# Three-layer attention stack on one Trainium2 core: two small units of the first attention moved to another PSUM bank, its side units spread over the slots, and a copy written as a maximum

## The chip, the cores and the metric

The kernel runs on one core of one Trainium2 chip. The metric is the device time of one execution in microseconds (us), the median of several runs.

## The reference

Four layers follow one another on `x` (4 batches of 256 tokens, 256 channels) with a context of 4 x 512 tokens. The change touches layer 0 and one instruction of layers 1 and 2.

```python
# layer 0: 16 heads of 16 channels; keys and values from the context and from x itself
h = jnp.concatenate([x, latents], axis=1)                # 512 + 256 tokens
q = (latents @ q_w + q_b).reshape(b, k_len, NH, DH)
kv = (h @ kv_w + kv_b).reshape(b, p + k_len, NH, DH, 2)
attn = jnp.einsum('bkhd,bnhd->bhkn', q, kmat) / DH       # masked, then softmax
attn_out = jnp.einsum('bhkn,bnhd->bkhd', attn, v).reshape(b, k_len, H)
attn_out = attn_out @ out_w + out_b + residual           # then rmsnorm and an MLP
# layers 1 and 2: a recurrence over 256 tokens with 32 heads of 8 x 8 states
a = k_t[:, :, :, None] * v_t[:, :, None, :]
out = jnp.einsum('bhk,bhkd->bhd', r_t, u * a + s)
s = a + w_t[:, :, :, None] * s
```

Layer 3 is two cross attentions over the context and an MLP.

## The kernel before

**Layer 0** (`perceiver()` of each engine) works on "quads": four heads of one batch, 16 quads `q` in all, four to a batch. The order of the work is written out by hand as a row of slots, `FIRST_SLOT` to `LAST_SLOT` (-40 to 202). All engines walk the same slots, each issuing its own part of a slot in the order of its loop. Quad `q` owns the slots 12q to 12q+11. What a TensorE slot holds:

- `column_scores(t)` (L694): one matmul of scores, keys by queries, into bank 4 or 5. ScalarE's `exp(t)` (L1560) reads it. The first one of a quad waits until the quad's row maxima have arrived by DMA (`ld_max`).
- `row_scores(n)` (L678, L681), in every even slot: two matmuls, or four half ones, into a pair of banks. VectorE's `row_max(n)` (L1186, L1188) reduces them. Six of these make a quad's maxima, and after the sixth, in the slots that are 2 modulo 12, a small maximum joins them (L1193).
- `by_values(c)` (L708), in odd slots: four matmuls that add into columns 0 to 255 of bank 6. Those of the first two key tiles of a quad come together, in slot 12q+7; the last one of quad q comes in slot 12q+15.
- at most one side unit, `side(k)`, from the list of `side_units()`. The units of the next batch are made while the present one is attended:
  - "C" (four to a batch, L633, L636): projections of keys and queries. ScalarE rounds the result (L1541), VectorE then takes the rest (`low`, L1164). 
  - "V" (three, L641): values, evicted by ScalarE (L1548).
  - "RK" and "RQ" (eight each, L648 to L650, L654 and L655): rows of keys and queries spread for the scores. RK is evicted by ScalarE (L1544), RQ by three instructions of VectorE (`latent_rows`, L1172, L1175).
  - "M" (one to a quad, L659): the row maxima transposed. ScalarE copies them (L1553), and two DMAs of SyncE's queue (`max_rows`, L494) write them into the queries as an extra row.
  - "B" (one to a quad, L662): sums of the weights spread over channels, from the values that ScalarE copied out of bank 6 (`values_out`, L1566). VectorE takes the reciprocal (L1200), GpSimd multiplies (L1857, L1859).

Slots of batch b count from 48(b-1). The first 17 units of the list (those ahead of slot -8) take the banks 4 to 7 in turn. All later ones, M and B among them, use bank 7 alone: each waits, on TensorE, until the unit ahead of it has been evicted. TensorE works in order, so what it waits for in `side` holds the scores behind it.

SyncE's queue walks a fixed list too: for each batch b `max_rows(4b+1)`, `max_rows(4b+2)`, then a wait for unit V 2 of batch b+1 and the load of the tokens of batch b+2 (`load_tokens`, L476 and L477, 512 and 256 KB; only for b = 0 and 1), then `max_rows(4b+3)` and `max_rows(4b+4)`.

**Layers 1 and 2** scan the state in 64 steps (`rwkv_step`). VectorE puts the initial state into the first column of a tile (L1231), multiplies keys and values into the rest (L1233) and scans along the tokens (L1241). GpSimd multiplies the scanned state (L1885), TensorE sums it.

Of the kernel before, what the change touches and what calls it, by code (L numbers as in the profile page):

```python
# [12 lines left out]
ALU = mybir.AluOpType  # L13
ACT = mybir.ActivationFunctionType
# [30 lines left out]
def side_units():  # L45

    out = []
    for b in range(B):
        at = 48 * (b - 1)
        out += [(at + 9 + k, "C", b, k) for k in range(4)]  # L50
        out += [(at + 21 + k, "V", b, k) for k in range(3)]
        for g in range(HP0):
            slot = at + 13 + 12 * (g // 2) + 4 * (g % 2)
            out += [(slot, "RK", b, g), (slot + 2, "RQ", b, g)]
    for q in range(QUADS):
        out += [(12 * q - 6, "M", q, 0), (12 * q + 20, "B", q, 0)]
    return sorted(out)


SIDE = side_units()  # L60
SIDE_AT = {x[0]: k for k, x in enumerate(SIDE)}
PLACE = {x[1:]: k for k, x in enumerate(SIDE)}
N_EARLY = sum(x[0] < -8 for x in SIDE)

BY_ACT = ("RK", "V", "M")
DONE = []
# [94 lines left out]
def build(nc, d, out, stop=9):  # L161
# [305 lines left out]
    with block:  # L467
# [108 lines left out]
        def _(pe):  # L576
# [35 lines left out]
            def perceiver():  # L612
                def side(k):

                    _, kind, b, i = SIDE[k]
                    before = k - (4 if k < N_EARLY else 1)
                    if k == N_EARLY:

                        before = max(j for j in range(k) if j % 4 == 3)
                    if before >= 0:  # L620
                        who, count = DONE[before]
                        pe.wait_ge(side_done[who], count)
                    bank = PS[:, 4 + k % 4 if k < N_EARLY else 7, :]
                    if kind == "C":
                        ct, late = i // 2, i % 2
                        if i == 0:
                            pe.wait_ge(ld_kw, 16)
                            pe.wait_ge(ld_h0, 32 * (b + 1))
                        if i == 1:
                            pe.wait_ge(ld_qw, 16)  # L630
                        cols = slice(TC, KEYS0) if late else slice(0, TC)
                        for c in range(CT):
                            ins = mm(bank[:, 0:T if late else TC], KW[:, c, ct * P:(ct + 1) * P], HTOK[:, c, cols], start=c == 0, stop=c == CT - 1)  # L633
                        if late:
                            for c in range(CT):
                                ins = mm(bank[:, T:2 * T], QW[:, c, ct * P:(ct + 1) * P], HTOK[:, c, cols], start=c == 0, stop=c == CT - 1)  # L636
                    elif kind == "V":
                        pe.wait_ge(ld_l0, 32)
                        for kt in (2 * i, 2 * i + 1):
                            for c in range(CT):  # L640
                                ins = mm(bank[:, (kt % 2) * E:(kt % 2 + 1) * E], HTOK[:, c, kt * P:(kt + 1) * P], VW[:, c, :],  # L641
                                         start=c == 0, stop=c == CT - 1)
                    elif kind == "RK":
                        ct, j = i // 4, i % 4
                        pe.wait_ge(side_done["dve"], DONE[PLACE["C", b, 2 * ct + 1]][1])
                        pe.wait_ge(p_pick, 1)
                        pe.wait_ge(p_mask, 1)
                        mm(bank, PICK_KH[:, j], KQ[0][:, ct, 0:TC], start=True, stop=False)  # L648
                        mm(bank, PICK_KL[:, j], KQ[1][:, ct, 0:TC], start=False, stop=False)
                        ins = mm(bank, MASK_ROWS_R, MASKB[:, b * TC:(b + 1) * TC], start=False, stop=True)  # L650
                    elif kind == "RQ":
                        ct, j = i // 4, i % 4
                        for at, cols, high, low in ((0, slice(TC, KEYS0), PICK_KH, PICK_KL), (T, slice(KEYS0, KEYS0 + T), PICK_QH, PICK_QL)):
                            mm(bank[:, at:at + T], high[:, j], KQ[0][:, ct, cols], start=True, stop=False)  # L654
                            ins = mm(bank[:, at:at + T], low[:, j], KQ[1][:, ct, cols], start=False, stop=True)  # L655
                    elif kind == "M":
                        pe.wait_ge(ld_const, N_CONST)
                        pe.wait_ge(p_mm, b + 1)
                        ins = pe.transpose(bank[0:8, 0:P], MXC[b % 2], IDENT)  # L659
                    else:  # L660
                        pe.wait_ge(p_ave, b + 1)
                        ins = mm(bank[:, 0:T], SUM0, AVE[b % 2], start=True, stop=True)  # L662
                    ins.then_inc(p_side, 1)

                def row_scores(n):
# [18 lines left out]
                def column_scores(t):  # L684
                    q, kt, r = t // 12, t % 12 // 2, t % 2
                    g = 2 * (q % 4) + r
                    if t % 12 == 0:
                        pe.wait_ge(ld_max, 32 * (q + 1))
                    if t == 0:
                        for who in ("act", "dve"):  # L690
                            pe.wait_ge(side_done[who], max(c for w, c in DONE[:N_EARLY] if w == who))
                    if t >= 2:
                        pe.wait_ge(p_exp, t - 1)
                    mm(PS[:, 4 + t % 2, :].rearrange("p (h n) -> p h n", h=2), KS[:, g, kt * P:(kt + 1) * P], QS[:, :, g, :],  # L694
                       start=True, stop=True).then_inc(p_st, 1)

                def by_values(c):
                    q, kt = c // 6, c % 6
                    b, m = q // 4, q % 4
                    if kt == 0:  # L700
                        if m == 0:
                            pe.wait_ge(side_done["act"], DONE[PLACE["V", b, 2]][1])
                        if q:
                            pe.wait_ge(p_ave, q)
                    pe.wait_ge(p_exp, 2 * c + 2)
                    for j in range(4):
                        head = 4 * m + j
# [4 lines left out]
                for t in range(FIRST_SLOT, LAST_SLOT):  # L712
# [6 lines left out]
                    if not odd and 0 <= c < 6 * QUADS and c % KT0:  # L719

                        for k in range(c - (c % KT0 == 1), c + 1):
                            by_values(k)
                    if t in SIDE_AT:
                        side(SIDE_AT[t])
                pe.wait_ge(ld_l0, 32)
                pe.wait_ge(p_mx, 24 * B)
                for i in range(NT):
# [371 lines left out]
        def _(dve):  # L1099
# [45 lines left out]
            def perceiver():  # L1145
# [11 lines left out]
                def low(k):  # L1157
                    _, _, b, i = SIDE[k]
                    ct, late = i // 2, i % 2
                    dve.wait_ge(p_high, 4 * b + i + 1)  # L1160
                    bank = PS[:, 4 + k % 4 if k < N_EARLY else 7, :]
# [6 lines left out]
                def latent_rows(k):  # L1168
                    g = SIDE[k][3]
                    dve.wait_ge(p_side, k + 1)  # L1170
                    bank = PS[:, 4 + k % 4 if k < N_EARLY else 7, :]
# [23 lines left out]
                def reciprocal(k):  # L1195
                    q = SIDE[k][2]
                    dve.wait_ge(p_side, k + 1)
                    if q >= 2:
                        dve.wait_ge(p_at, q - 1)
                    dve.reciprocal(RCP[q % 2], PS[:, 7, 0:T]).then_inc(p_side_dve, 1)  # L1200

                for t in range(FIRST_SLOT, LAST_SLOT):
                    n, odd = divmod(t + S_AHEAD, 2)
                    if not odd and 0 <= n < 24 * B:
                        row_max(n)
                    if t in SIDE_AT:
                        k = SIDE_AT[t]
# [16 lines left out]
            def rwkv_step(r, h, place):  # L1224
# [3 lines left out]
                H, (ct, j) = HALVES[h], divmod(it, S8)  # L1228
                AE, SE = H.AE[it % 2], H.SE[it % 2]
                if not odd:  # L1230
                    chain.link(dve.tensor_copy(AE[:, :, 0], S0[:, ct, j, H.batches]))  # L1231
                    dve.wait_ge(r_rep[h], STEPS * r + it + 1)
                    dve.tensor_tensor(AE[:, :, 1:TX], by_batch(half_bank(h, 2 + it % 2)), by_batch(H.KC[:, ct, :]), ALU.mult).then_inc(r_ae[h], 1)  # L1233
                    return
# [268 lines left out]
        def _(act):  # L1503
# [26 lines left out]
            def perceiver():  # L1530
                act.wait_ge(ld_first, N_FIRST)

                def side(k):
                    _, kind, b, i = SIDE[k]
                    act.wait_ge(p_side, k + 1)
                    bank = PS[:, 4 + k % 4 if k < N_EARLY else 7, :]
                    if kind == "C":
                        ct, late = i // 2, i % 2
                        parts = ((TC, 0, T, "k_b"), (KEYS0, T, T, "q_b")) if late else ((0, 0, TC, "k_b"),)
# [10 lines left out]
                    elif kind == "M":  # L1550
                        if b >= 2:
                            act.wait_ge(ld_max, 32 * (b - 1))
                        A(MT[b % 2], bank[0:8, 0:P], ACT.Copy, scale=-1.0).then_inc(p_side_act, 1)  # L1553

                def exp(t):
                    c, r = divmod(t, 2)
# [9 lines left out]
                    A(AVE[q % 2], PS[:, 6, 0:T], ACT.Copy).then_inc(p_ave, 1)  # L1566

                for t in range(FIRST_SLOT, LAST_SLOT):
                    if 0 <= t < T_END:
                        exp(t)  # L1570
                    if t in SIDE_AT and SIDE[SIDE_AT[t]][1] in ("C", "RK", "V", "M"):
                        side(SIDE_AT[t])
                    q, left = divmod(t - 16, 12)
                    if left == 0 and 0 <= q < QUADS:
                        values_out(q)
                norm(0, True, "post_w", None, lambda ct, half: XN0[:, ct, half * HALF:(half + 1) * HALF])
                mlp(0, HID0, "l0_b1", ACT.Gelu_apprx_tanh)

# [506 lines left out]
```

## Time and profile before

| what | us |
| --- | --- |
| median of 3 runs (2055.59 to 2058.45) | 2056.11 |
| the profiled execution, its own time | 2050.8 |
| its span, first to last instruction | 2048.8 |
| TensorE (PE) busy | 1841.7 (90%) |
| VectorE (DVE) busy | 1402.1 (68%) |
| ScalarE (ACT) busy | 945.2 (46%) |
| GpSimd (POOL) busy | 529.3 (26%) |

The span is one execution. Busy time is summed over the span for each engine; the weight loads of TensorE (PEld) overlap its matmuls. In a row of the waits, the engine and line named first stood idle until the one behind the arrow had finished. In a row of the timeline, the idle time ahead of the instruction and what ended it stand in brackets. The mean granted clock of TensorE over the span is 0.957 of full speed.

### The profile page before, as it was taken

The numbers are of one execution on the slowest core, as the hardware profiler recorded it, in microseconds if no ns is written. First come the engines' busy times: TensorE is split into PE (matmuls) and PEld (weight loads), VectorE is DVE, ScalarE is ACT, GpSimd is POOL, SyncE is SP. The second block draws the span as 40 slices with busy tenths as digits, with TensorE's granted clock in tenths as the row PEclk, the third lists the DMA queues.
The fourth block names the chain that finished last, engine by engine and source line by source line (L and its number), as shares of the span: only waits on it lengthen the run. The fifth ranks groups of instructions, "written<-read, shape, count | busy, mean of one in ns | idle before, by whom it ended". The sixth has DMA issues, their size and how long they took to land.

```text
span 2048.8 us, 30887 instructions
## 1 busy us (share of the span) xinstructions
PE 1841.7 (90%) x10128; PEld 1386.4 (68%) x10128; DVE 1402.1 (68%) x3122; ACT 945.2 (46%) x2039; POOL 529.3 (26%) x960
## 2 busy tenths in 40 slices
PE   7888898988887886699999999996999999999979
PEld 4545455633443443488888988885888889888856
DVE  7566574048967685568778888775688778877740
ACT  2444454231323233445555555553455555555531
POOL 3000001002311231133344343422243433434210
PEclk9999999998999997799999999997999999999979
DMA  3000002020200010100000000000000000000010
GB/s 136 16 1 17 1 2 103 1 102 0 74 9 0 0 52 32 31 9 22 14 21 10 18 21 13 10 14 19 9 22 14 21 8 21 18 15 10 1 42 21
DMA packets 18505, 48.40 MB, mean 24 GB/s; under 512 B 2292, under 2 KB 8823, under 8 KB 16631
## 3 DMA queue, kind: packets, MB, share of 16 engines
q1 hardware_dynamic: 18424, 47.34, 7.1%
q8 instruction: 48, 0.79, 0.2%
q14 instruction: 33, 0.27, 0.0%
HBM read 46.22 MB, written 1.05 MB: 23 GB/s over the span
## 4 chain that ended last, share of the span: by engine, by line
PE 50%; DVE 6%; issue 3%; ACT 3%; DVEq 0%; ACTq 0%
PE psum L960 40%; PE psum L997 5%; PE psum L600 1%; PE psum L608 1%; ACT arena L1700 1%; DVE a_probs_low L1450 1%; DVE small L1399 1%; PE psum L917 1%; PE psum L1061 1%; DVE x_by_token L1424 0%; DVE arena L1132 0%; PE psum L587 0%; PE psum L1062 0%; DVE small L1411 0%; DVE small L1409 0%
## 5 line engine op out<-in xcount | busy, mean ns | idle before, releaser
L1794 POOL TENSOR_TENSOR arena<-arena,small 128x32 f32<-128x32 f32 x256 | 61.3, 239 | 706.1 <-DVE small L1411 706.1
L1700 ACT ACTIVATE arena<-psum,small 128x512 f32<-128x512 f32 x256 | 175.6, 686 | 133.9 <-DVE small L1405 131.3
L960 PE MATMUL psum<-a_probs_high,a_values_high 128*128 128x256 f32 x512 | 147.5, 288 | 34.4 <-issue 19.5
L1450 DVE TENSOR_TENSOR a_probs_low<-psum,a_probs_high 128x512 fp32r<-128x512 f32 x256 | 176.3, 689 | 1.6 <-ACT a_probs_high L1724 1.6
L1399 DVE TENSOR_REDUCE small<-psum 128x1 f32<-128x512 f32 x256 | 174.4, 681 | 3.7 <-PE psum L960 3.7
L1795 POOL TENSOR_SCALAR arena<-arena,small 128x480 f32<-128x480 f32 x256 | 170.9, 667 | 0.0
L1691 ACT ACTIVATE a_keys_high<-psum,arena 128x512 fp32r<-128x512 f32 x128 | 88.2, 689 | 162.6 <-PE psum L960 162.6
L997 PE MATMUL psum<-selections,arena 128*128 128x128 f32 x1024 | 156.5, 277 | 0.0
L1885 POOL TENSOR_TENSOR arena<-arena 128x512 f32<-128x512 f32 x64 | 80.1, 1253 | 285.8 <-DVE arena L1241 218.6
L1724 ACT ACTIVATE a_probs_high<-psum 128x512 fp32r<-128x512 f32 x256 | 151.7, 592 | 3.2 <-PE psum L997 1.6
L960 PE MATMUL psum<-a_value_weights_high,ctx_high 128*128 128x256 f32 x512 | 145.3, 284 | 0.3 <-DVE a_queries_low L1380 0.2
L960 PE MATMUL psum<-a_probs_high,a_values_low 128*128 128x256 f32 x512 | 144.4, 282 | 0.0
L960 PE MATMUL psum<-a_probs_low,a_values_high 128*128 128x256 f32 x512 | 144.2, 282 | 0.0
L960 PE MATMUL psum<-a_value_weights_high,ctx_low 128*128 128x256 f32 x512 | 143.6, 281 | 0.0
L960 PE MATMUL psum<-a_value_weights_low,ctx_high 128*128 128x256 f32 x512 | 143.5, 280 | 0.0
L1560 ACT ACTIVATE arena<-psum 128x512 f32<-128x512 f32 x192 | 112.9, 597 | 65.2 <-PE psum L694 62.8
L1689 ACT ACTIVATE a_values_high<-psum 128x512 fp32r<-128x512 f32 x128 | 76.6, 598 | 137.2 <-PE psum L960 137.2
L997 PEld LDWEIGHTS psum<-selections,arena 128*128 128x128 f32 x1024 | 124.8, 143 | 13.5 <-issue 0.4
L1380 DVE SCALAR_TENSOR_TENSOR a_keys_low<-psum,arena,a_keys_high 128x512 fp32r<-128x512 f32 x128 | 95.9, 749 | 46.5 <-ACT a_keys_high L1691 46.2
L960 PEld LDWEIGHTS psum<-a_probs_high,a_values_high 128*128 128x128 f32 x512 | 96.6, 189 | 45.7 <-issue 43.6
L1417 DVE TENSOR_TENSOR a_heads_low<-psum,a_heads_high 128x256 fp32r<-128x256 f32 x128 | 54.4, 425 | 86.9 <-ACT a_heads_high L1705 86.9
L960 PE MATMUL psum<-ctx_high,a_weights_high 128*128 128x512 f32 x256 | 103.0, 402 | 11.1 <-DVE a_rows_low L1369 11.1
(258 smaller groups left out, 4998.0 us busy)
## 6 DMA issues: line engine op xcount, KB each, us to landing
arena<-in_wp SPq DMA_DIRECT2D x32, 257.0 KB, 2.7
arena<-in_w SPq DMA_DIRECT2D x4, 1024.0 KB, 5.9
ctx_by_channel<-in_wqt SPq DMA_DIRECT2D x2, 2048.0 KB, 11.5
ctx_by_channel<-in_wof SPq DMA_DIRECT2D x2, 2048.0 KB, 8.2
arena<-in_wo SPq DMA_DIRECT2D x32, 128.0 KB, 2.0
arena<-in_wv SPq DMA_DIRECT2D x16, 256.0 KB, 2.8
rwkv_weights<-in_rw SPq DMA_DIRECT2D x1, 3040.0 KB, 10.1
arena<-in_rw SPq DMA_DIRECT2D x1, 3040.0 KB, 10.1
```

The costliest lines, as they stand in the source:

```text
L960: ins = mm(out, x[u], y[v], start=k == 0 and j == 0, stop=k == len(lhsTs) - 1 and j == len(PARTS) - 1)
L997: ins = pe.transpose(PS[:, T_BANKS[n % 2], k * P:(k + 1) * P], P3[:, n % 4, k * P:(k + 1) * P], IDENT)
L1380: ins = dve.scalar_tensor_tensor(dst, bank, WB[p][:, WHICH[what]:WHICH[what] + 1], high.bitcast(F32), ALU.add, ALU.subtract)
L1399: dve.tensor_reduce(small(0, n, p), PS[:, n % 2, :], AX.X, ALU.max).then_inc(a_mx, 1)
L1450: dve.tensor_tensor(PT3[n // 2 % 2][1][:, :, cols], PS[:, T_BANKS[n % 2], :].rearrange("p (k n) -> p k n", k=KT3), PT3[n // 2 % 2][0][:, : ...
L1560: A(PT0[c % 4][:, r, :], PS[:, 4 + t % 2, :], ACT.Exp, scale=1.0 / D0).then_inc(p_exp, 1)
L1689: ins = A(dst, bank.rearrange("p (k n) -> p k n", k=2), ACT.Copy)
L1691: ins = A(dst, bank, ACT.Identity, bias=WB[p][:, WHICH[what]:WHICH[what] + 1])
L1700: A(P3[:, n % 4, :], PS[:, n % 2, :], ACT.Exp, bias=small(1, n, p), scale=SCALE3, accum_out=small(2, n, p)).then_inc(a_exp, 1)
L1724: A(PT3[n // 2 % 2][0][:, :, (n % 2) * P:(n % 2 + 1) * P], PS[:, T_BANKS[n % 2], :].rearrange("p (k n) -> p k n", k=KT3), ACT.Copy).then_i ...
L1795: pool.tensor_scalar(row[:, LEAD:], row[:, LEAD:], rec, 1.0, ALU.mult, ALU.mult).then_inc(a_p, 1)
L1885: pool.tensor_tensor(by_batch(H.RS[it % 2]), H.SE[it % 2][:, :, 0:T], by_batch(H.RC[:, ct, :]), ALU.mult).then_inc(r_rs[h], 1)
```

## The change

Seven edits, all in the order and place of work in layer 0 but the last:

1. The units C of batches 1 to 3 go from the slots 9, 10, 11, 12 of their batch to -3, -1, 9, 11, and the units V from 21, 22, 23 to 21, 23, 33 (for batch 0, too).
2. M goes from slot 12q-6 to 12q-8, B of quad q from 12q+20 to 12q+17. B there shares a slot with an RK and comes ahead of it.
3. M and B leave bank 7 and its ring. M writes columns 256 to 383 of bank 6, B columns 256 to 511. C, V, RK and RQ keep the ring.
4. Waits of TensorE: M of quad b waits for `values_out` of quad b-2 (and the first M for a unit of bank 6), B of quad b for ScalarE's copy of M of quad b+2, and the first `by_values` of a quad for VectorE's reciprocal of the quad ahead.
5. ScalarE's `values_out` comes ahead of `exp` in its slot instead of behind the side unit.
6. A slot may hold several side units.
7. In the recurrence, the copy of the initial column becomes a maximum of the column with itself.

```diff
-        out += [(at + 9 + k, "C", b, k) for k in range(4)]
-        out += [(at + 21 + k, "V", b, k) for k in range(3)]
+        out += [(at + slot, "C", b, k) for k, slot in enumerate((9, 10, 11, 12) if b == 0 else (-3, -1, 9, 11))]
+        out += [(at + slot, "V", b, k) for k, slot in enumerate((21, 23, 33))]
...
-        out += [(12 * q - 6, "M", q, 0), (12 * q + 20, "B", q, 0)]
+        out += [(12 * q - 8, "M", q, 0), (12 * q + 17, "B", q, 0)]
...
+RING = [k for k, x in enumerate(SIDE) if x[1] not in ("M", "B")]
+IN_RING = {k: n for n, k in enumerate(RING)}
+N_EARLY = sum(SIDE[k][0] < -8 for k in RING)
+SIDE_BANK = {k: 4 + n % 4 if n < N_EARLY else 7 for k, n in IN_RING.items()}
...
-                    before = k - (4 if k < N_EARLY else 1)
...
+                    if k in IN_RING:
+                        n = IN_RING[k]
+                        before = n - (4 if n < N_EARLY else 1)
...
                     elif kind == "M":
                         pe.wait_ge(ld_const, N_CONST)
                         pe.wait_ge(p_mm, b + 1)
-                        ins = pe.transpose(bank[0:8, 0:P], MXC[b % 2], IDENT)
+                        if b == 0:
...
+                        elif b >= 2:
+                            pe.wait_ge(p_ave, b - 1)
+                        ins = pe.transpose(PS[0:8, 6, T:T + P], MXC[b % 2], IDENT)
                     else:
                         pe.wait_ge(p_ave, b + 1)
-                        ins = mm(bank[:, 0:T], SUM0, AVE[b % 2], start=True, stop=True)
+                        if b + 2 < QUADS:
+                            pe.wait_ge(side_done["act"], DONE[PLACE["M", b + 2, 0]][1])
+                        ins = mm(PS[:, 6, T:2 * T], SUM0, AVE[b % 2], start=True, stop=True)
...
                         if q:
-                            pe.wait_ge(p_ave, q)
+                            pe.wait_ge(side_done["dve"], DONE[PLACE["B", q - 1, 0]][1])
+                        else:
+                            pe.wait_ge(side_done["act"], DONE[PLACE["M", 1, 0]][1])
...
-                dve.reciprocal(RCP[q % 2], PS[:, 7, 0:T]).then_inc(p_side_dve, 1)
+                dve.reciprocal(RCP[q % 2], PS[:, 6, T:2 * T]).then_inc(p_side_dve, 1)
...
-                    chain.link(dve.tensor_copy(AE[:, :, 0], S0[:, ct, j, H.batches]))
+                    chain.link(dve.tensor_tensor(AE[:, :, 0], S0[:, ct, j, H.batches], S0[:, ct, j, H.batches], ALU.max))
...
                 for t in range(FIRST_SLOT, LAST_SLOT):
-                    if 0 <= t < T_END:
-                        exp(t)
...
                     q, left = divmod(t - 16, 12)
                     if left == 0 and 0 <= q < QUADS:
                         values_out(q)
+                    if 0 <= t < T_END:
+                        exp(t)
```

## Rows read from the trace of the kernel before

**Rows 1.** Windows: busy us of each engine while layer 0 is attended (granted clock next to last).

```profile
core 0: us, PE busy (x) PEld busy (x) DVE busy (x) ACT busy (x) POOL busy (x), PEclk, DMA share, GB/s
41.00:333.00 292.00, 254.00 (x1563) 143.33 (x1563) 180.43 (x218) 144.52 (x276) 17.36 (x29) 0.99 0.05 17
```

**Rows 2.** Waits of TensorE, 41 to 333 us: total us, times, longest.

```profile
PE psum L662 <- DVE p_queries L1175: 9.2, 12, 0.8
PE psum L633 <- DVE p_compact_low L1164: 8.3, 9, 1.0
PE psum L648 <- DVE p_queries L1175: 7.7, 13, 1.2
PE psum L641 <- DVE arena L1200: 4.3, 3, 1.4
PE psum L648 <- DVE p_compact_low L1164: 3.1, 3, 1.0
PE psum L633 <- DVE arena L1200: 2.9, 2, 1.4
```

**Rows 3.** Timeline of TensorE, a quad without C and V, slots 99 to 104.

```profile
210.07 0.39 PE L694 MATMUL psum<-p_queries,p_keys 128*128 128x512 f32 x1
210.40 0.64 PE L708 MATMUL psum<-arena 128*32 128x256 f32 x8
210.97 0.39 PE L654 MATMUL psum<-p_compact_high,p_pick 128*128 128x256 f32 x1
...
211.55 0.39 PE L694 MATMUL psum<-p_queries,p_keys 128*128 128x512 f32 x1
...
213.18 0.50 PE L648 MATMUL psum<-p_compact_high,p_pick 128*128 128x512 f32 x1 [0.55 <-DVE p_queries L1175]
...
215.11 0.27 PE L659 MATMUL psum<-selections,arena 128*8 128x128 f32 x1
...
218.76 0.70 PE L662 MATMUL psum<-arena 128*128 128x256 f32 x2 [0.77 <-DVE p_queries L1175]
```

**Rows 4.** Timeline of all engines: VectorE between two slots, and what TensorE waits for.

```profile
134.36 0.48 DVE L1172 TENSOR_SCALAR p_keys<-psum,channel_vectors 128x256 fp32r<-128x256 f32 x1 [0.84 <-PE psum L655]
...
135.76 1.23 DVE L1188 TENSOR_REDUCE arena<-psum 128x4 f32<-128x1024 f32 x1
...
136.91 1.75 DVE L1200 RECIPROCAL arena<-psum 128x256 f32<-128x256 f32 x1
...
138.71 3.55 PE L633 MATMUL psum<-rwkv_weights,arena 128*128 128x512 f32 x4 [1.43 <-DVE arena L1200]
```

**Rows 5.** The same timeline: ScalarE's exponential and its copy of the maxima.

```profile
129.01 0.60 ACT L1560 ACTIVATE arena<-psum 128x512 f32<-128x512 f32 x1 [0.88 <-PE psum L694]
...
132.46 0.26 ACT L1553 ACTIVATE p_max_rows<-psum 8x128 fp32r<-8x128 f32 x1
```

**Rows 6.** TensorE's clock behind that wait, and a unit C at full clock.

```profile
140.00:142.00 2.00, 2.00 (x4) 0.73 (x3) 0.00 (x0) 0.00 (x0) 0.04 (x1) 0.53 0.00 0
```

```profile
221.68 1.98 PE L633 MATMUL psum<-rwkv_weights,arena 128*128 128x512 f32 x4 [1.43 <-DVE arena L1200]
```

**Rows 7.** Timeline and DMA issues: the token load behind the last V, and the first maxima.

```profile
90.98 1.99 PE L641 MATMUL psum<-arena,rwkv_weights 128*128 128x256 f32 x8
...
93.66 0.61 SPq L477 DMA_DIRECT2D rwkv_weights<-in_xT  x1
```

```profile
rwkv_weights<-in_xT SPq DMA_DIRECT2D x1, 256.0 KB, 4.4
```

```profile
41.04 1.38 SPq L494 DMA_DIRECT2D p_queries<-p_max_rows  x2
```

```profile
43.50 0.49 PE L694 MATMUL psum<-p_queries,p_keys 128*128 128x512 f32 x1 [0.75 <-DMA p_queries<-p_max_rows]
```

**Rows 8.** The copy of the initial column: all 64, and one beside GpSimd.

```profile
L1231 DVE COPY arena<-start_states x64: 135/146/1060, 461.8 to 777.6; 128x2 f32<-128x2 f32 x64
```

```profile
488.13 1.48 POOL L1885 TENSOR_TENSOR arena<-arena 128x512 f32<-128x512 f32 x1 [6.32 <-PE psum L866]
...
488.57 1.06 DVE L1231 COPY arena<-start_states 128x2 f32<-128x2 f32 x1
```

More of the change, by code:

```diff
@@ L55, in side_units @@
     for q in range(QUADS):
-        out += [(12 * q - 6, "M", q, 0), (12 * q + 20, "B", q, 0)]
+        out += [(12 * q - 8, "M", q, 0), (12 * q + 17, "B", q, 0)]
     return sorted(out)
 SIDE = side_units()
-SIDE_AT = {x[0]: k for k, x in enumerate(SIDE)}
+SIDE_AT = {}
+for _k, _x in enumerate(SIDE):
+    SIDE_AT.setdefault(_x[0], []).append(_k)
 PLACE = {x[1:]: k for k, x in enumerate(SIDE)}
-N_EARLY = sum(x[0] < -8 for x in SIDE)
+RING = [k for k, x in enumerate(SIDE) if x[1] not in ("M", "B")]
+IN_RING = {k: n for n, k in enumerate(RING)}
+N_EARLY = sum(SIDE[k][0] < -8 for k in RING)
+SIDE_BANK = {k: 4 + n % 4 if n < N_EARLY else 7 for k, n in IN_RING.items()}
 BY_ACT = ("RK", "V", "M")
@@ L615, in side @@
                     _, kind, b, i = SIDE[k]
-                    before = k - (4 if k < N_EARLY else 1)
[L617 to L623, printed above, removed]
+                    if k in IN_RING:
+                        n = IN_RING[k]
+                        before = n - (4 if n < N_EARLY else 1)
+                        if n == N_EARLY:
+                            before = max(m for m in range(n) if m % 4 == 3)
+                        if before >= 0:
+                            who, count = DONE[RING[before]]
+                            pe.wait_ge(side_done[who], count)
+                        bank = PS[:, SIDE_BANK[k], :]
                     if kind == "C":
@@ L658, in side @@
                         pe.wait_ge(p_mm, b + 1)
-                        ins = pe.transpose(bank[0:8, 0:P], MXC[b % 2], IDENT)
+                        if b == 0:
+                            who, count = DONE[RING[max(m for m in range(N_EARLY) if m % 4 == 2)]]
+                            pe.wait_ge(side_done[who], count)
+                        elif b >= 2:
+                            pe.wait_ge(p_ave, b - 1)
+                        ins = pe.transpose(PS[0:8, 6, T:T + P], MXC[b % 2], IDENT)
                     else:
                         pe.wait_ge(p_ave, b + 1)
-                        ins = mm(bank[:, 0:T], SUM0, AVE[b % 2], start=True, stop=True)
+                        if b + 2 < QUADS:
+                            pe.wait_ge(side_done["act"], DONE[PLACE["M", b + 2, 0]][1])
+                        ins = mm(PS[:, 6, T:2 * T], SUM0, AVE[b % 2], start=True, stop=True)
                     ins.then_inc(p_side, 1)
@@ L690, in column_scores @@
                         for who in ("act", "dve"):
-                            pe.wait_ge(side_done[who], max(c for w, c in DONE[:N_EARLY] if w == who))
+                            pe.wait_ge(side_done[who], max(DONE[k][1] for k in RING[:N_EARLY] if DONE[k][0] == who))
                     if t >= 2:
@@ L722, in perceiver @@
                             by_values(k)
-                    if t in SIDE_AT:
-                        side(SIDE_AT[t])
+                    for k in SIDE_AT.get(t, ()):
+                        side(k)
                 pe.wait_ge(ld_l0, 32)
@@ L1160, in low @@
                     dve.wait_ge(p_high, 4 * b + i + 1)
-                    bank = PS[:, 4 + k % 4 if k < N_EARLY else 7, :]
+                    bank = PS[:, SIDE_BANK[k], :]
                     parts = ((TC, 0, T, "k_b"), (KEYS0, T, T, "q_b")) if late else ((0, 0, TC, "k_b"),)
@@ L1170, in latent_rows @@
                     dve.wait_ge(p_side, k + 1)
-                    bank = PS[:, 4 + k % 4 if k < N_EARLY else 7, :]
+                    bank = PS[:, SIDE_BANK[k], :]
                     dve.tensor_scalar(KS[:, g, TC:KEYS0], bank[:, 0:T], cv("k_one"), None, ALU.add)
@@ L1205, in perceiver @@
                         row_max(n)
-                    if t in SIDE_AT:
-                        k = SIDE_AT[t]
+                    for k in SIDE_AT.get(t, ()):
                         if SIDE[k][1] == "C":
@@ L1535, in side @@
                     act.wait_ge(p_side, k + 1)
-                    bank = PS[:, 4 + k % 4 if k < N_EARLY else 7, :]
+                    bank = PS[:, SIDE_BANK.get(k, 6), :]
                     if kind == "C":
@@ L1552, in side @@
                             act.wait_ge(ld_max, 32 * (b - 1))
-                        A(MT[b % 2], bank[0:8, 0:P], ACT.Copy, scale=-1.0).then_inc(p_side_act, 1)
+                        A(MT[b % 2], bank[0:8, T:T + P], ACT.Copy, scale=-1.0).then_inc(p_side_act, 1)
                 def exp(t):
@@ L1568, in perceiver @@
                 for t in range(FIRST_SLOT, LAST_SLOT):
-                    if 0 <= t < T_END:
-                        exp(t)
-                    if t in SIDE_AT and SIDE[SIDE_AT[t]][1] in ("C", "RK", "V", "M"):
-                        side(SIDE_AT[t])
                     q, left = divmod(t - 16, 12)
@@ L1575, in perceiver @@
                         values_out(q)
+                    if 0 <= t < T_END:
+                        exp(t)
+                    for k in SIDE_AT.get(t, ()):
+                        if SIDE[k][1] in ("C", "RK", "V", "M"):
+                            side(k)
                 norm(0, True, "post_w", None, lambda ct, half: XN0[:, ct, half * HALF:(half + 1) * HALF])
```

## The prediction

> **What bounds the kernel now.** I read the windows first, to see what the stage that the change touches is short of: from 41 to 333 us TensorE is busy 254 us of 292, VectorE 180 and ScalarE 145 [rows 1]. TensorE is the bound, and the 38 us in which it stands are the most that a new order of units can win there. The waits of TensorE say whose they are [rows 2]: 35.5 us belong to side units that wait for the unit ahead of them in bank 7. They are B behind an RQ one slot earlier (9.2, 12 times), C behind C one slot earlier (8.3, 9 times), RK behind an RQ (7.7, 13 times) or behind the last C (3.1, 3 times), and V or C behind a reciprocal one slot earlier (4.3 and 2.9, 5 times). The timeline of a quad gives the price of each piece of a slot [rows 3], that of VectorE the order in which it serves them [rows 4]. Last I looked at SyncE's queue, since the change moves units that its waits name [rows 7], and at the clock: behind a wait of 1.43 us it ran at 0.53 of full speed, about the lower of its two levels (1.2 of 2.4 GHz) [rows 6].
>
> **What goes.** M and B leave the ring, C and V stand two slots apart, and no reciprocal lies in bank 7. If all six kinds of waits went, that is 35.5 us. The slow clock goes with them: the C behind the reciprocal took 3.55 us [rows 4] against 1.98 for the same unit after an equal wait at full clock [rows 6], so 1.6 us. The windows have this twice behind reciprocals, of five such waits; I take 3.2 us. Together 38.7.
>
> **What comes, a quad's slots 3 to 7.** From the start of the column scores of slot 3 = 0, with starts from [rows 3]: `by_values` at 0.33, RQ at 0.90, column scores of slot 4 at 1.48. From there to the point at which RK could issue (211.55 to 213.18 less the wait of 0.55) are 1.08 us with two column scores and one row score. So M falls at about 2.2, and B is due at about 2.6.
> - **M** waits for `values_out` of two quads earlier, which ScalarE now does ahead of the exponential of slot 4: started at about 1.0, when the last `by_values` ends (0.33 + 0.64), and no longer than an exponential (0.60, [rows 5]), it is done before 2.2. It also waits for the joined row maxima, which have two slots instead of four: the reduction takes 1.23 [rows 4] and fits; should VectorE be late, M waits up to 1.2. I cost it at nothing.
> - **B** waits for ScalarE's copy of M: M at 2.2 + 0.27 [rows 3], ScalarE's exponential of slot 4 ends at about 2.5, the copy takes 0.26 [rows 5], so B starts at 2.85 and TensorE stands 0.2, in 14 quads: 2.8 us. B's own work is old, 0.35. Bounds: 0 and 0.6 a quad, an exponential.
> - **RK** behind B comes at 3.2. The latent rows of RQ, at 1.6 + 1.40 (134.36 to 135.76, [rows 4]), are ready at 3.0, so the old wait of 0.55 is covered, barely.
> - **`by_values` of the next quad**, in slot 7, now waits for the reciprocal. On TensorE: RK, column, row until 3.2 + 1.93 (213.18 to 215.11) = 5.1, column scores, 5.4. On VectorE, in its order: latent rows until 3.0, the row maximum of slot 4 (1.23) until 4.25, the reciprocal (1.75) until 6.0. So TensorE stands 0.6 in some 12 quads: 7.2 us. Behind it stand everything of slot 7 and the scores of slot 8. Bounds: 0 where VectorE is early, 1.8 where another row maximum stands in front. I take the counted 0.6. In the last three quads no RK and RQ lie between, so TensorE arrives sooner than the reciprocal by some 1.2: 3.6 us.
> - **C** now has a column score and a `by_values` more between it and the next unit, 0.9 us (0.33 + 0.57), against waits of 0.92 (8.3 / 9) and 1.03 (3.1 / 3). Row maxima can stand in front of VectorE's part; I take 0.3 for each of the ten units behind slot 0: 3.0 us, between 0 and 9.
> New waits together: 16.6 us.
>
> **The early slots.** Two C of batch 1 (1.98 for one, [rows 6]) move ahead of slot 0, one V of batch 0 (1.99, [rows 7]) moves later, to where the row maxima of VectorE set the pace. The C leave the main stretch but lengthen this one on VectorE; I take nothing, within 3 us either way.
>
> **SyncE's queue.** This is the cost that the order doesn't show at first sight. The third V now runs in slot 48b+33, and the maxima of quad 4b+3, made in slot 48b+28, are queued behind the wait for it and behind the tokens. Their column scores stand at slot 48b+36. Before, V was through at 48b+23 and M came at 48b+30. From the start of V: SyncE issues the second token load at 2.68 (93.66 less 90.98), it lands 4.4 later, at 7.1 [rows 7]. The maxima are issued behind it at 3.3; alone they would land 2.46 later (41.04 to 43.50), at 5.75, in the same queue behind the tokens not before 7.1. TensorE, after V (1.99, its tail beside the next issue, so some 1.65), 1.08 and 0.9 for the slots 34 and 35, wants them at 3.6. So it stands 3.5 us, at least 2.1, and for 5 if the landing is late. Nothing else runs then, since the exponentials have no more scores. It happens for b = 0 and 1. Both waits are longer than those that halved the clock: 1.6 us each on top (0 at best). Together 10.2 us. I take the queued landing because both go through the one queue.
>
> **The maximum.** The copy takes 0.146 us at the median, the longest 1.06 [rows 8]. That one began 0.44 into a GpSimd product and ended when it did, at 489.6: it was held. The timeline has five above 0.4; with the longest's excess of 0.91 each, 4.6 us. No row shows a maximum of this size: it gains at most these 4.6, and loses at most some 2 if each of 64 takes 0.03 more. I take nothing. The Trainium skill, SBUF — State Buffer, section "Who interferes with whom", says that a VectorE instruction with two SBUF inputs contends with a GpSimd instruction that reads SBUF, as a copy in a two-port mode does, the later one blocking; by that rule the maximum, both inputs in SBUF, is held just as long and the gain is 0, whereas a maximum that never meets GpSimd would give the 4.6. The held copy agrees with the rule's half on copies.
>
> **Sum.** 38.7 - 16.6 - 10.2 = 11.9 us less. Against the profiled execution (2050.8, of which 2.0 lie outside the span) that is 2038.9; the median of the runs shown is 5.3 above it, so 2044.2. What follows layer 0 depends on its end and moves with it.
>
> **The rivals.**
> - *The queue costs nothing:* the maxima reach the queries ahead of the tokens' bulk, or TensorE comes to slot 36 later than I count. For it: they are 2 KB, and TensorE waits elsewhere in between. Against: 2.1 us of lateness even alone. Then 22.1 us less, 2034.
> - *Slower, by the reciprocal:* VectorE comes to it one row maximum later than counted, because the latent rows start late. Each quad then waits 1.8 in place of 0.6, 12 x 1.23 = 14.8, and in two quads of five the clock halves, 12 x 0.4 x 1.6 = 7.7: 11.9 - 22.5 = 10.6 slower, 2066.7. It decides once the wait passes 1.6 (0.6 + 11.9 / 12). For it: VectorE is busy without a break from slot 2 to slot 7. Against: B is ready at 3.6, ahead of VectorE's turn at 4.25.
> - *Only moved:* the waits of C stay whole (9 instead of 3) and the queue costs 5 + 1.6 twice (13.2). Then 11.9 - 6 - 3 = 2.9 less, 2053, and with the early stretch at its worst, none.
> - *The maximum frees VectorE:* 4.6 more, 2039.6. Against it stands the rule above; for it, only that the copies are held at all.
>
> **How the numbers follow.** The forecast has 0.52, the free queue 0.18, the slow reciprocal 0.10, only moved 0.12, the freed maximum 0.08. A measurement of this kernel can tell 0.2%, 4.1 us, from no change. Faster by more than that are the forecast nearly whole (its own range, by the bounds of the reciprocal and the queue, is 2036 to 2052), the free queue, the freed maximum and a little of the moved: 0.78. Within it is most of the moved and the rim of the forecast: 0.13. Slower is the slow reciprocal: 0.09. The range 2032 to 2057 leaves out the slow reciprocal and the rim of the free queue.
>
> **What would show it.** Right: the six waits of [rows 2] are gone or under 0.5 each; a new wait of L708 for the reciprocal L1200 of about 0.6 appears some 12 times; two waits of L694 for the DMA of the maxima of about 3.5, with a half clock behind them; layer 0 ends some 12 us earlier, and nothing else moves. Wrong: no wait on that DMA (the queue), L708 waiting over 1.6 (the reciprocal), the C still waiting near 1 us, or the recurrence shorter by more than 2 us.

## The result, and the profile after

The changed kernel takes 2037.9 us (median of 4 runs, 2034.8 to 2039.2) against 2057.0 for the kernel before (4 runs beside it): ratio 0.9914, with a 95% interval of 0.9898 to 0.9929, which is 14.6 to 21.0 us less. The forecast was 2044, with 2032 to 2057 as its range. The profiled execution's span is 2032.8 us against 2048.8.

The waits of TensorE from 38 to 333 us in the changed kernel (total us, times, longest), to be held against [rows 2]. Lines have moved: `column_scores` is L711 now, `by_values` L728, B L679, C L641 and L644, V L649, RK L656, the latent rows L1195, the reciprocal L1220, ScalarE's copy of M L1572.

```profile
PE psum L711 <- DMA p_queries<-p_max_rows: 7.5, 2, 3.8
PE psum L728 <- DVE arena L1220: 7.3, 12, 1.4
PE psum L679 <- ACT p_max_rows L1572: 3.0, 14, 0.2
PE psum L656 <- DVE p_compact_low L1184: 2.7, 6, 0.9
PE psum L641 <- DVE p_queries L1195: 1.7, 1, 1.7
PE psum L728 <- issue: 1.5, 3, 0.5
PE psum L641 <- DVE p_compact_low L1184: 1.1, 1, 1.1
PE psum L656 <- DVE p_queries L1195: 0.7, 1, 0.7
```

Of the six kinds of wait that were to go, B behind an RQ and both behind reciprocals are gone. C behind C is one wait of 1.1 in the early slots (those ahead of slot 0), RK behind an RQ one of 0.7. RK behind a C has 2.7 us left, and a C behind an RQ waits 1.7 in the early slots, which is new. In their place stand the DMA of the maxima, the reciprocal in front of `by_values`, and M's copy in front of B.

The timeline of TensorE in the changed kernel, first the plain stretch that answers to [rows 3]:

```profile
262.58 0.28 PE L674 MATMUL psum<-selections,arena 128*8 128x128 f32 x1
262.61 0.48 PE L711 MATMUL psum<-p_queries,p_keys 128*128 128x512 f32 x1
263.30 0.67 PE L679 MATMUL psum<-arena 128*128 128x256 f32 x2 [0.21 <-ACT p_max_rows L1572]
263.62 0.58 PE L656 MATMUL psum<-p_compact_high,p_pick 128*128 128x512 f32 x1
...
266.43 1.07 PE L728 MATMUL psum<-arena 128*32 128x256 f32 x16 [0.46 <-DVE arena L1220]
...
277.07 0.28 PE L674 MATMUL psum<-selections,arena 128*8 128x128 f32 x1
```

B waits 0.21, RK follows it at once, `by_values` waits 0.46. From M to M a quad without C and V takes 14.49 us (262.58 to 277.07); before, the same took 15.40 (from the line below, of the kernel before, to the M at 215.11 in [rows 3]).

```profile
199.71 0.27 PE L659 MATMUL psum<-selections,arena 128*8 128x128 f32 x1
```

The same quad's VectorE in the changed kernel: latent rows, row maximum, reciprocal, without a break, in the order that the sum was made from.

```profile
262.09 0.48 DVE L1192 TENSOR_SCALAR p_keys<-psum,channel_vectors 128x256 fp32r<-128x256 f32 x1
262.49 0.97 DVE L1195 TENSOR_SCALAR p_queries<-psum,channel_vectors 64x256 fp32r<-64x256 f32 x2
263.49 1.23 DVE L1206 TENSOR_REDUCE arena<-psum 128x2 f32<-128x1024 f32 x1
264.63 1.75 DVE L1220 RECIPROCAL arena<-psum 128x256 f32<-128x256 f32 x1
```

Then the place where the maxima come late, in the changed kernel, SyncE's queue first:

```profile
97.67 0.61 SPq L482 DMA_DIRECT2D rwkv_weights<-in_ctxT  x1
98.32 0.61 SPq L483 DMA_DIRECT2D rwkv_weights<-in_xT  x1
98.98 1.31 SPq L500 DMA_DIRECT2D p_queries<-p_max_rows  x2
```

```profile
88.59 0.27 PE L674 MATMUL psum<-selections,arena 128*8 128x128 f32 x1
...
102.82 0.80 PE L711 MATMUL psum<-p_queries,p_keys 128*128 128x512 f32 x1 [3.69 <-DMA p_queries<-p_max_rows]
...
112.49 0.27 PE L674 MATMUL psum<-selections,arena 128*8 128x128 f32 x1
```

The tokens are issued when the third V is through, the maxima behind them, and column scores that were due at 99.1 start at 102.82. What follows runs at half clock: the window from 104 to 112 has a granted clock of 0.51, the lower level. (In rows of this kind, [rows 1] too, the granted clock is the third number from the end; the DMA share and GB/s follow it.)

```profile
104.00:112.00 8.00, 8.00 (x33) 4.09 (x32) 2.63 (x4) 3.11 (x6) 0.00 (x0) 0.51 0.01 2
```

To see where the time went by stages, I took from each trace the start of the output projection (the end of layer 0's attention) and of the first and last scan of the recurrence. Stages in which nothing changed show how much an execution varies by itself.

| us | before | after |
| --- | --- | --- |
| start to output projection | 334.8 | 320.3 |
| projection to first scan | 128.8 | 126.9 |
| first to last scan | 316.5 | 316.5 |
| from there to the last row that GpSimd scales in layer 3 | 1179.5 | 1178.9 |
| rest | 89.2 | 90.2 |

So 14.5 us lie in layer 0's attention, where they were expected. "Projection to first scan" holds the same code in all kernels of this study and takes 126.9 to 129.5 us in them, so its 1.9 can't be put down to the change.

### The profile page after: what moved, and what is told of

The parts are those of the page before. It is cut to its first block, busy times and chain, and to the rows that moved or that the text cites. A ratio compares the mean times of both kernels' runs of the same rounds, so it can differ in the third digit from the quotient of the medians.

```text
span 2032.8 us, 30885 instructions
## 1 busy us (share of the span) xinstructions
PE 1836.6 (90%) x10128; PEld 1387.4 (68%) x10128; DVE 1398.5 (69%) x3122; ACT 947.3 (47%) x2039; POOL 530.8 (26%) x960
## 3 DMA queue, kind: packets, MB, share of 16 engines
HBM read 46.22 MB, written 1.05 MB: 23 GB/s over the span
## 4 chain that ended last, share of the span: by engine, by line
PE 51%; DVE 6%; issue 3%; ACT 3%; DVEq 0%; ACTq 0%
PE psum L980 40%; PE psum L1017 5%; PE psum L606 1%; PE psum L614 1%; ACT arena L1720 1%; DVE a_probs_low L1469 1%; DVE small L1418 1%; PE psum L937 1%; PE psum L1081 1%; DVE x_by_token L1443 0%; DVE arena L1152 0%; PE psum L1104 0%; PE psum L593 0%; PE psum L1082 0%; DVE small L1430 0%
## 5 line engine op out<-in xcount | busy, mean ns | idle before, releaser
L980 PE MATMUL psum<-a_probs_high,a_values_high 128*128 128x256 f32 x512 | 146.9, 287 | 36.5 <-issue 21.7
L980 PE MATMUL psum<-ctx_high,a_weights_high 128*128 128x512 f32 x256 | 102.8, 401 | 11.1 <-DVE a_rows_low L1388 11.1
## 6 DMA issues: line engine op xcount, KB each, us to landing
ctx_by_channel<-in_wqt SPq DMA_DIRECT2D x2, 2048.0 KB, 11.3
```

Of the source, the lines that this page charges most:

```text
L980: ins = mm(out, x[u], y[v], start=k == 0 and j == 0, stop=k == len(lhsTs) - 1 and j == len(PARTS) - 1)
```

## The experiments

All were timed against the kernel before; ratios are to it, with 95% intervals. On this scale the changed kernel stands at 0.9914. Beside each ratio stands when the output projection starts in its profile: the end of layer 0's attention in one execution. The run a1_copy, whose layer 0 is that of the changed kernel, repeats it, 320.3 again. But two things in such a time need not come from the edit: how late the first M comes, and how long the granted clock was at its lower level in layer 0. From the traces (the clock in windows of 0.1 us, from 28 us to the projection):

| run | projection starts | first M | clock low, us |
| --- | --- | --- | --- |
| before | 334.8 | 40.4 | 10.5 |
| changed | 320.3 | 36.5 | 20.8 |
| a1_copy | 320.3 | 36.4 | 20.7 |
| a2_queue | 303.9 | 35.4 | 0 |
| b3_maxima_first | 307.5 | 37.2 | 0 |
| a3_spacing | 347.5 | 38.4 | 27.8 |
| a4_bank | 319.5 | 40.7 | 10.5 |
| b1_rcp_first | 314.9 | 36.6 | 14.0 |
| b2_both | 303.5 | 36.9 | 3.5 |
| b4_late_c | 308.3 | 36.1 | 6.9 |

The changed kernel, a1_copy, a2_queue, b1, b2 and b3 run the same work up to the first M, which still differs by 1.8 us among them.

**a1_copy: the maximum undone.**

```diff
-chain.link(dve.tensor_tensor(AE[:, :, 0], S0[:, ct, j, H.batches], S0[:, ct, j, H.batches], ALU.max))
+chain.link(dve.tensor_copy(AE[:, :, 0], S0[:, ct, j, H.batches]))
```

> The changed kernel with one edit undone: the initial column of the recurrence is a copy again. My theory: the maximum does nothing, because it is held by GpSimd's products as the copy is; the profiles already show 64 maxima at a median of 142 ns, the longest 1056, against 146 and 1060 for the copies. Then the time is that of the changed kernel, about 2037.9 us, within 2 us. Rival: the maximum brought part of the 7 us by which the change did better than forecast; then this run is 3 to 5 us slower than the changed kernel, about 2042.

Measured: 2036.9 us, ratio 0.9912 (0.9897 to 0.9927); first to last scan 316.4 against 316.5. The maximum does nothing that can be measured. The instruction's rows, of the changed kernel and of a1_copy (count: minimum/median/maximum ns):

```profile
L1250 DVE TENSOR_TENSOR arena<-start_states x64: 129/142/1056, 445.5 to 761.2; 128x2 f32<-128x2 f32 x64
```

```profile
L1250 DVE COPY arena<-start_states x64: 134/145/1064, 445.5 to 761.2; 128x2 f32<-128x2 f32 x64
```

The longest are the same, and at the same place; in the changed kernel:

```profile
471.78 1.47 POOL L1905 TENSOR_TENSOR arena<-arena 128x512 f32<-128x512 f32 x1 [6.33 <-PE psum L886]
...
472.22 1.05 DVE L1250 TENSOR_TENSOR arena<-start_states 128x2 f32<-128x2 f32 x1
```

The maximum begins 0.44 into GpSimd's product and ends with it at 473.3, as the copy of [rows 8] did. The Trainium skill, SBUF — State Buffer, section "Who interferes with whom", says that a VectorE instruction with two SBUF inputs contends with a GpSimd instruction that reads SBUF; the trace agrees, with 1.05 us for two columns.

**a2_queue: the maxima ahead of the token load.**

```diff
                 max_rows(4 * b + 2)
+                max_rows(4 * b + 3)
                 if b + 2 < B:
                     sp.wait_ge(p_side, PLACE["V", b + 1, 2] + 1)
                     load_tokens(b + 2)
-                max_rows(4 * b + 3)
```

> The changed kernel with SyncE's queue in another order: the maxima of quad 4b+3 are taken ahead of the wait for the third V and of the token load. My theory: the two waits of TensorE for the DMA of the maxima (7.5 us in the changed kernel's profile) go, and with them the two stretches of half clock behind them, which lasted some 9 us each and cost about 3.8 us each (9.7 us from slot 36 to M, where the same slots of another quad take 5.9). So 15 us faster than the changed kernel, about 2023. Rival: the clock falls there anyway, for another cause; then only the 7.5 us go, about 2030. Second rival: the next transfer, the tokens, is late instead, and nothing is gained.

Measured: 2022.8 us, ratio 0.9849 (0.9836 to 0.9862), projection at 303.9. The quad that took from M to M 23.9 us (88.59 to 112.49) takes 16.2 here, at full clock throughout:

```profile
87.43 0.28 PE L674 MATMUL psum<-selections,arena 128*8 128x128 f32 x1
...
103.66 0.28 PE L674 MATMUL psum<-selections,arena 128*8 128x128 f32 x1
```

```profile
94.00:104.00 10.00, 10.00 (x66) 5.95 (x64) 6.33 (x8) 6.08 (x12) 0.00 (x0) 1.00 0.27 80
```

So one late transfer cost 7.7 us, of which 3.7 are the wait that the profile shows and 4.0 the half clock behind it; the other one cost 7.5 (23.8 against 16.2). The first theory holds; both rivals fall.

**b3_maxima_first: the maxima behind the wait for V, ahead of the load.**

```diff
                 if b + 2 < B:
                     sp.wait_ge(p_side, PLACE["V", b + 1, 2] + 1)
+                max_rows(4 * b + 3)
+                if b + 2 < B:
                     load_tokens(b + 2)
-                max_rows(4 * b + 3)
```

> The changed kernel in which the maxima of quad 4b+3 still stand behind the wait for the third V, but ahead of the token load. It tells the two halves of the lateness apart. My theory: most of it is the load in front (two issues of 0.65 us and a landing behind 768 KB); the wait for V alone leaves the maxima landing some 4.5 us after V's start, against 3.6 wanted, so about 0.9 us of wait twice, and no half clock behind so short a wait. So about 2025. Rival: the wait for V is the cause and the load only follows; then the waits stay over 2 us each, the clock halves, and the time is above 2031.

Measured: 2025.4 us, ratio 0.9847 (0.9824 to 0.9870), projection at 307.5. The waits for the DMA are 0.8 each, and behind them the clock stays at 1.00 (window 100 to 110):

```profile
PE psum L712 <- DMA p_queries<-p_max_rows: 1.6, 2, 0.8
```

```profile
100.00:110.00 10.00, 8.97 (x47) 5.07 (x47) 6.93 (x9) 5.96 (x12) 0.00 (x0) 1.00 0.27 81
```

So the load in front makes 2.9 of the 3.7 us, and with it the half clock. The two quads are 0.9 us longer each than in a2_queue; the rest of the 3.6 between the two projections is the first M, 1.8 later.

**a3_spacing: only C and V moved, from the kernel before.**

```diff
-        out += [(at + 9 + k, "C", b, k) for k in range(4)]
-        out += [(at + 21 + k, "V", b, k) for k in range(3)]
+        out += [(at + slot, "C", b, k) for k, slot in enumerate((9, 10, 11, 12) if b == 0 else (-3, -1, 9, 11))]
+        out += [(at + slot, "V", b, k) for k, slot in enumerate((21, 23, 33))]
```

> The kernel before with only C and V moved to the new slots; M and B stay in bank 7's ring at their old slots. My theory: the waits of C (8.3 + 3.1 us) fall to about 3, but SyncE's queue now has the maxima behind the token load, 7.5 us of waits and 7.6 of clock, and the third V stands one slot behind a B and waits 1.4 for its reciprocal. So 3 to 8 us slower than the kernel before, about 2062. Rival: the spacing of C and V is the better part of the gain; then 8 to 15 us faster than before, about 2045.

Measured: 2065.1 us, ratio 1.0048 (1.0033 to 1.0064), projection at 347.5, 12.7 us later than before. The direction is the theory's, the size is larger. With B still at 12q+20, one slot ahead of an odd one, more of the moved V and C stand right behind a reciprocal:

```profile
PE psum L641 <- DVE arena L1200: 8.5, 6, 1.4
PE psum L648 <- DVE p_queries L1175: 7.6, 13, 1.2
PE psum L694 <- DMA p_queries<-p_max_rows: 7.6, 2, 3.8
PE psum L633 <- DVE arena L1200: 5.7, 4, 1.4
```

Ten waits of 1.4 instead of the five of [rows 2]: I had added one kind, the third V, and missed the C. The clock was low for 27.8 us, in five stretches, against 10.5 us in three before, and no experiment parts its share from that of the waits.

**a4_bank: only M and B moved.** The changed kernel with C and V at their old slots.

```diff
-        out += [(at + slot, "C", b, k) for k, slot in enumerate((9, 10, 11, 12) if b == 0 else (-3, -1, 9, 11))]
-        out += [(at + slot, "V", b, k) for k, slot in enumerate((21, 23, 33))]
+        out += [(at + 9 + k, "C", b, k) for k in range(4)]
+        out += [(at + 21 + k, "V", b, k) for k in range(3)]
```

> The changed kernel with C and V at their old slots: only M and B move, to bank 6 and to their new slots, with the new waits and ScalarE's new order. My theory: the waits behind B and in front of it go (9.2, 7.7, 4.3, 2.9 us, and the clock behind two of them, 3.2), the new ones (3.0 for M's copy, 7.3 for the reciprocal, some 3 in the last quads) come, the waits of C stay (11.4), and no maxima are late. So 13 to 18 us faster than the kernel before, about 2041. Rival: bank 6 alone gains little because the reciprocal only takes the place of the ring; then within 5 us of the kernel before, about 2055.

Measured: 2035.7 us, ratio 0.9904 (0.9889 to 0.9920), projection at 319.5. The whole gain of the change is here, in the total and in layer 0. The waits of C are as before, the others as in the changed kernel:

```profile
PE psum L641 <- DVE p_compact_low L1184: 8.3, 9, 1.0
PE psum L728 <- DVE arena L1220: 7.4, 12, 1.4
PE psum L656 <- DVE p_compact_low L1184: 3.1, 3, 1.0
```

Held against a2_queue (303.9), moving C and V is worth 15.6 us in these two executions, once M and B are out of the ring and the maxima come in time. Of this an estimated 4.6 are the 10.5 us of low clock that a4_bank's execution has in the early slots and a2_queue's has not (priced as in the quad above, 4.0 us for the 9.1 from 102.8 to 111.9); by the ratios, 0.9904 and 0.9849, it is 11.3. Held against the changed kernel (320.3) it is worth nothing, since the late maxima take it all back.

**b1_rcp_first: the reciprocal ahead of the row maximum.** VectorE skips `row_max` of slot 12q+16 and does it behind the reciprocal of slot 12q+17.

```diff
-                    if not odd and 0 <= n < 24 * B:
+                    if not odd and 0 <= n < 24 * B and not (t >= 16 and t % 12 == 4):
                         row_max(n)
...
                             reciprocal(k)
+                    n, odd = divmod(t - 1 + S_AHEAD, 2)
+                    if t - 1 >= 16 and (t - 1) % 12 == 4 and not odd and 0 <= n < 24 * B:
+                        row_max(n)
```

> The changed kernel with one swap on VectorE: the reciprocal of B is taken ahead of the row maximum of the slot before it (12q+16), not behind it. My theory: the wait of the next quad's first by_values (7.3 us in the changed kernel, 0.46 in each of nine quads) is that row maximum, 1.23 us, standing in front of the reciprocal; with the swap B's result at 3.6 is taken at once and ready at 5.4, when by_values is due. So the wait falls to about 3 (the last three quads, where no row maximum stands in front, keep theirs), and the kernel is 4 to 5 us faster than the changed one, about 2032.5. Rival: the row scores, whose banks come free 1.75 us later, wait instead, and the time stays at 2037.

Measured: 2034.5 us, ratio 0.9898 (0.9877 to 0.9919), projection at 314.9. The wait behaves as expected, 3.3 in three places, so it was the row maximum in front of it. But a new one comes two slots on, where VectorE now reaches the latent rows later and V and C stand behind them:

```profile
PE psum L728 <- DVE arena L1220: 3.3, 3, 1.4
...
PE psum L649 <- DVE p_queries L1195: 1.8, 6, 0.3
PE psum L641 <- DVE p_queries L1195: 1.1, 4, 0.3
```

The waits of `by_values` (7.3, and 1.5 that the trace lays to "issue") became 3.3, and the new ones add 2.9. The intervals of this run and of the changed kernel overlap. The projection starts 5.4 us earlier, but only half of that is the swap. In the first quad with late maxima TensorE waits as long as in the changed kernel (3.65 against 3.69), yet the clock is low only from 101.9 to 105.5 instead of from 101.5 to 111.9, and the quad takes 21.1 us instead of 23.9:

```profile
102.00:105.00 3.00, 2.55 (x12) 1.36 (x12) 0.87 (x1) 1.04 (x2) 0.00 (x0) 0.50 0.01 2
106.00:110.00 4.00, 4.00 (x25) 2.41 (x24) 2.33 (x5) 2.85 (x6) 0.00 (x0) 1.00 0.00 0
```

The other quads, from the second M to the last, are together 2.7 us shorter. That is what the swap brought in this execution, against 4 to 5 expected.

**b2_both: that swap and the queue's order of a2_queue together.**

> The changed kernel with the swap of the reciprocal and the maxima ahead of the token load in SyncE's queue. If the two are independent, 15 + 4.5 us faster than the changed kernel, about 2018. Rival: with the long waits gone VectorE has no slack to make good the later row maximum, and only the 15 of the queue remain, 2022.5.

Measured: 2021.7 us, ratio 0.9835 (0.9811 to 0.9858), projection at 303.5: the best of all, but by 0.4 us in layer 0 against a2_queue, where 4 to 5 were expected; by the totals the rival's 2022.5 is as near. Between the second M and the last, b2 takes 3.3 us less, so the swap does gain beside the queue's order. That gain is hidden by two things. Behind the last M, b2 takes 1.3 longer: there the clock halved this time, at the wait of 1.40 for the reciprocal (0.50 from 287 to 289). And its first M comes 1.5 later, ahead of all that the swap touches.

```profile
287.08 1.93 PE L728 MATMUL psum<-arena 128*32 128x256 f32 x16 [1.40 <-DVE arena L1220]
```

**b4_late_c: C of batch 1 back behind slot 0**, from a2_queue.

```diff
-enumerate((9, 10, 11, 12) if b == 0 else (-3, -1, 9, 11))
+enumerate((9, 10, 11, 12) if b < 2 else (-3, -1, 9, 11))
```

> The kernel a2_queue (the changed one with the maxima ahead of the token load) with the four C of batch 1 at the old slots 9 to 12 instead of -3, -1, 9 and 11. It prices the term of the early slots, which I had taken at nothing within 3 us. My theory: the two C that go back cost about 1.6 each in the main stretch and bring back four waits near 0.9, some 6.5 us, and the early stretch becomes shorter by the 3.2 by which column scores began later (46.7 against 43.5) and by the wait of 0.9 behind the second C, 4.1 in all. So 1 to 4 us slower than a2_queue, about 2025. Rival: moving them ahead of slot 0 cost as much as it brought, and the time is that of a2_queue, 2022.8.

Measured: 2026.5 us, ratio 0.9854 (0.9831 to 0.9877), projection at 308.3. By the ratio it can't be told from a2_queue, by layer 0 it is 4.4 us later, 0.7 of which it has from the start (its first M is that much later). Between its first M and its third it takes 3.7 us more, and the rest of layer 0 is the same. But in this execution the clock was low there from 43.1 to 50.0, with TensorE busy throughout, which by the price above is an estimated 3.0 of the 3.7:

```profile
44.00:50.00 6.00, 6.00 (x19) 4.46 (x18) 3.93 (x7) 2.99 (x7) 0.00 (x0) 0.50 0.00 1
```

Ahead of it the row scores wait 1.63 us for VectorE's row maximum. a4_bank, with C at the old slots too, has the same wait and a low clock behind it (48.8 to 52.4), while none of the six executions with C moved and M and B out of the ring has a low clock in these slots. So the half clock may belong to the old place of C; a single execution doesn't show it.

## Why the prediction held, and which of its steps missed

The time lay in the range, on the forecast's side, and the mechanisms were the ones named, at their places. But the forecast was 11.9 us and layer 0 gave 14.5, and that is the difference of two larger misses of opposite sign, so that the sum came so near is luck. Nor does the time by itself choose among the mechanisms: 2037.9 is nearer to two rivals, the freed maximum (2039.6) and the free queue (2034), than to the forecast's 2044. The rows and runs exclude both: the DMA's waits are there, and a1_copy is no slower.

| step of the sum | forecast | measured in layer 0 |
| --- | --- | --- |
| queue: two waits | -7.0 | -7.5 |
| queue: half clock behind them | -3.2 | -7.7 |
| all else together | +22.1 | +29.7 |
| sum | +11.9 | +14.5 |

- **SyncE's queue.** The place, the number and the length of the waits were right (3.5 forecast, 3.7 measured), and so was the choice of the queued landing: b3_maxima_first shows that the tokens in front make the difference. The step that failed is the price of the clock, "1.6 us each on top": a2_queue puts wait and clock together at 7.7 and 7.5 (the quads 3 and 7, from M to M), 15.2, and so the clock at 4.0 and 3.7. I had taken the price from a wait of 1.43, at which the clock was low for 3.5 us (138.4 to 141.9); here it was low for 10.4 (101.5 to 111.9, and 180.0 to 190.4). The length of the wait doesn't settle it: at a wait of 3.65 in b1_rcp_first the clock was low for 3.6 us, which cost 1.4 (that quad against the same in b2_both, less the wait), and at 3.75 and 3.83 in a3_spacing for 7.0 and 3.5. What does settle it no run separates.
- **The reciprocal.** 0.6 in 12 quads and 3.6 in the last three were forecast, 10.8; the rows show 7.3, nine of them at 0.46, and three more waits of 0.5 that the trace lays to "issue" at the same instruction: 8.8. The rival in which a second row maximum stood in front fell; that the first one stands there b1_rcp_first shows.
- **B and M.** 2.8 for B, 3.0 measured, 14 times 0.21. M was to cost nothing: two waits of 0.3 (0.6).
- **C.** 3.0 forecast, 2.7 measured behind slot 0, and two waits of 1.7 and 1.1 in the early slots. So the sign "gone or under 0.5 each" was not wholly met: with the longest RK behind a C (0.9) and the one behind an RQ (0.7), four waits of 0.7 to 1.7 are left.
- **The early slots**, "I take nothing": b4_late_c puts them at 3.7, of which an estimated 3.0 are half clock in its one execution. The waits and the clock aren't parted there, so a value for the move by itself stays open.
- **A wait's price.** The step "B's own work is old, 0.35" was wrong, in the direction opposite to the miss on the clock. From the waits alone a plain quad should have lost 1.32 - 0.67 = 0.65; it lost 0.91 (15.40 to 14.49). The other 0.26, some 3 us in 12 quads, lies in the matmuls next to the moved B, whose starts now follow each other more closely; no run separates it further.
- **The maximum** was put at nothing, and a1_copy has it there: 316.4 against 316.5 us of scans.

What stays open: by the ratio the time fell by 17.7 us, three more than layer 0, though the interval reaches down to 14.6. In the profiled executions 1.9 of the rest lie between the projection and the first scan, where the code is the same, and there the clock goes with them: over all ten traces this stage takes 126.9 to 127.6 us where the clock was low for 14.1 to 14.7 of them, and 128.6 to 129.5 where it was low for 17.9 to 21.5 (before: 18.2; changed: 14.7). Whether the change brings this about or the execution does is not shown. The items above don't add up exactly to the 29.7 of the table either.

## What to carry to other kernels

Before moving a unit in an order written by hand, look for every queue that waits for its count, DMA queues above all: here a move by ten slots was free on the compute engines and put a 2 KB transfer behind 768 KB, for 7.7 us each time. Look in such a list for small urgent transfers behind large ones that nobody needs yet; moving one line (a2_queue) brought nearly as much again as the whole change. Price a long wait of TensorE not by its idle time alone but with the stretch at half clock behind it, and as a range: waits of 3.7 us cost between 1.4 and 4.0 more in these runs. Before a time from one execution is put down to an edit, look where its clock was low.

## What the runs showed of the hardware

The granted clock didn't follow the length of the waits. Behind 0.83 us it stayed at 1.00 (b3_maxima_first). At 1.4 it fell in some places and not in others: in b2_both to 0.50, in a2_queue not at the same wait. At every wait of 3.65 to 3.83 it fell, but for 3.5 us (a3_spacing) to 10.4 (the changed kernel), and it stayed at 0.50 although TensorE was busy without a break (8.00 of 8.00 in the window from 104 to 112). And a VectorE maximum of two columns took 1.05 us beside a GpSimd product, against 0.14 at the median, as the copy that it replaced did (1.06 and 0.146).
